# ScalarE's closing compares at every fourth slot, and zero products at the head of the first stage, in a GNN and expert kernel

**Profile.** How to read it: one execution, slowest core, us unless ns; L and a number is a source line. 1 busy time by engine, 2 the same in 40 slices (tenths; PEclk the granted TensorE clock), 3 DMA queues, 4 the chain that set the end, 5 groups by cost and what they waited for, 6 DMA issues and landing times. The chain is left out here.

```text
span 952.9 us, 17755 instructions
## 1 busy us (share of the span) xinstructions
PE 846.1 (89%) x4088; PEld 654.1 (69%) x4089; DVE 650.4 (68%) x1764; ACT 626.1 (66%) x1393; POOL 601.6 (63%) x615
## 2 busy tenths in 40 slices
PE   6988888878788888888888888979999999999997
PEld 3445666656566666665656655658888999999996
DVE  6856787877787787777777777755787455455553
ACT  4426777777787778877887788864545555555553
POOL 2327777777676667666766676508901577767765
PEclk9997999999999999999999999998999999999999
DMA  8547877777777777777767777714881344444444
GB/s 252 173 145 232 253 239 239 239 229 239 215 228 223 224 219 220 219 220 212 230 213 227 210 222 233 190 37 127 283 266 37 60 74 73 76 67 74 74 69 53
DMA packets 91000, 169.46 MB, mean 178 GB/s; under 512 B 17608, under 2 KB 56910, under 8 KB 90840
## 3 DMA queue, kind: packets, MB, share of 16 engines
q0 software_dynamic: 43696, 122.35, 47.2%
q1 hardware_dynamic: 46232, 44.79, 16.0%
q10 hardware_dynamic: 944, 0.92, 0.3%
HBM read 146.98 MB, written 21.43 MB: 177 GB/s over the span
## 5 line engine op out<-in xcount | busy, mean ns | idle before, releaser
L993 POOL DMA_INDIRECT gath<-q_rows,idx_t x408 | 389.4, 954 | 175.5 <-issue 87.4
L1060 DVE SCALAR_TENSOR_TENSOR h_lo<-bank,h_hi 128x512 fp32r<-128x512 f32 x327 | 219.8, 683 | 86.1 <-ACT h_hi L1242 85.9
L1242 ACT ACTIVATE h_hi<-bank 128x512 fp32r<-128x512 f32 x327 | 190.6, 598 | 95.5 <-issue 48.7
L1381 PE MATMUL bank<-p_hi,ohT 128*128 x287 | 126.5, 441 | 71.1 <-ACT bank L1223 44.0
L1223 ACT ACTIVATE bank<-gath 128x512 f32<-128x512 f32 x287 | 173.7, 605 | 5.1 <-DMA gath<-q_rows,idx_t 4.8
L1425 PE MATMUL agg_ps<-h_hi,oh 128*128 128x512 f32 x408 | 163.1, 400 | 2.6 <-DVE h_lo L1060 2.6
L1426 PE MATMUL agg_ps<-h_lo,oh 128*128 128x512 f32 x408 | 162.6, 399 | 0.0
L1381 PEld LDWEIGHTS bank<-p_hi,ohT 128*128 128x128 f32 x287 | 54.4, 190 | 128.7 <-issue 121.9
L1992 POOL DMA_INDIRECT out<-y_out,sca_i x56 | 92.9, 1659 | 41.3 <-issue 13.7
L1382 PE MATMUL bank<-p_lo,ohT 128*128 x287 | 114.3, 398 | 0.0
L2096 PE MATMUL bank<-tokT,fw_now 128*128 128x128 f32 x896 | 109.3, 275 | 0.8 <-ACT tokT L2052 0.8
(11 more groups left out here) (287 smaller groups left out, 1285.6 us busy)
## 6 DMA issues: line engine op xcount, KB each, us to landing
rows_sb<-rel_blocks SPq DMA_DIRECT2D x102, 128.0 KB, 4.0
fw<-in_L_ffn_W SPq DMA_DIRECT2D x16, 512.0 KB, 5.1
gath<-q_rows,idx_t POOLq DMA_INDIRECT x408, 4.1
q_rows<-q_buf SPq DMA_DIRECT2D x25, 256.0 KB, 2.5
out<-x_all SPq DMA_DIRECT2D x28, 128.0 KB, 4.2
x_all<-in_x SPq DMA_DIRECT2D x25, 128.0 KB, 2.4
xm_rows<-xt SPq DMA_DIRECT2D x25, 128.0 KB, 3.7
x_all<-in_x SPq DMA_DIRECT2D x2, 640.0 KB, 10.7
```

The source lines that it names most:

```text
L993: pool.indirect_dma_start(out=gath[:, j % RING, :], out_offset=None, in_=q_rows[:, :], in_offset=bass.IndirectOffsetOnAxis(ap=idx_t[:, j:j ...
L1060: dve.scalar_tensor_tensor(out=h_lo[:, j % LO_RING, :], in0=z_of(slot0, j), scalar=0.0, in1=h_hi[:, j % HI_RING, :].bitcast(F32), op0=ALU. ...
L1242: actv.activation(h_hi[:, j % HI_RING, :], z_of(slot0, j), ACT.Relu).then_inc(s_hi, 1)
L1381: pe.matmul(z, w, p_hi[:, tile, :], start=False, stop=True, skip_group_check=True)
```

**Timings so far.**

- time, median of 3 (lowest to highest): 960.06 us (957.4 to 961.09)
- profiled execution: time / span: 954.75 us / 952.9 us
- granted TensorE clock, mean: 0.986
- busy: PE / DVE / ACT / POOL: 846.1 / 650.4 / 626.1 / 601.6 us
- first stage: PE busy from 8 to 71 us: 58.1 of 63 us
- edge loop: PE busy from 200 to 300 us: 87.4 of 100 us
- DMA moved: 169.46 MB

**Task.**

```python
x = x + gnn(layernorm(x), ...)
def gnn(x, W1, b1, W2, b2, edge_index):
    src, tgt = edge_index
    x_i, x_j = x[tgt], x[src]
    feat = concatenate([x_i, x_j - x_i], axis=-1)       # 512 wide
    h = relu(feat @ W1 + b1)                            # 512 wide
    msg = h @ W2 + b2
    out = segment_sum(msg, tgt, num_segments=3125)
    deg = segment_sum(ones, tgt, num_segments=3125)
    return out / (deg + 1e-8)
x = x + ffn(layernorm(x), ...)                          # top 2 of 8 experts
```

**Patch.** ScalarE no longer closes behind every slot of the first pass: it does so behind the last slot of each group of four (and behind the last two slots of all), comparing the number of the group's first slot with that of the next slot. It loads the numbers at steps of four, five per 16 slots instead of 17, but for the last round. A tile between the first and the last that has fewer than four slots now raises the flag `unsorted`, which leads to further passes. In the first stage TensorE issues 18 zero products ahead of the first transpose and 3 behind it; the clearing of `zero_r` moves to the front of GpSimd's list; the count product and VectorE's part of it move back, behind Q's second product on TensorE; turns and roots change places a little.

```diff
+FIRST_WAKE, NEXT_WAKE = 18, 3
...
+        ROOTS_AT = {3: 2, 4: 4, 5: 7, 6: 14, 7: 16}
...
             def _(pool):
+                pool.memset(zero_r[:].bitcast(F32), 0.0).then_inc(s_bc, 1)
                 pool.memset(ones_mat[:], 1.0).then_inc(s_const, 1)
...
+                    then(dve.tensor_scalar(too_short[:, 2:NT], last_f[:, 1:NT - 1], float(GROUP), None, ALU.is_lt))
+                    now()
+                    then(dve.tensor_reduce(shortest[:, :], too_short[:, 2:NT], AX.X, ALU.max))
+                    now()
+                    then(dve.tensor_tensor(unsorted[:], unsorted[:], shortest[:, :], ALU.max))
                     now()
...
                 statistics(2)
+                invert(2)
                 count_firsts()
-                invert(2)
...
-                        if t == STATS_AT[k] + 1:
+                        if t == ROOTS_AT[k]:
                             invert(k)
...
                 normalise(1)
                 normalise(2)
+                turn(1)
+                turn(2)
                 root(2)
-                turn(1)
                 normalise(3)
                 for t in range(NT):
-                    if t + 2 < NT:
+                    if 2 < t + 2 < NT:
                         turn(t + 2)
...
+                def zero_products(n):
+                    for _ in range(n):
+                        pe.matmul(deg_ps[:, 1, :], zero_r[:], zero_r[:].unsqueeze(1).to_broadcast([P, KH, P]), start=True, stop=True)
+
+                pe.wait_ge(s_bc, 1)
+                zero_products(FIRST_WAKE)
                 pe.wait_ge(s_const, 4)
                 turn(0)
+                zero_products(NEXT_WAKE)
                 pe.wait_ge(s_w[1], 16)
                 for t in range(NT):
                     if t == 1:
                         turn(1)
                         turn(2)
+                    if t == 2:
                         pe.wait_ge(s_cnt, 1)
                         pe.matmul(deg_ps[0:NT, 1, 0:1], first_lt[0:ER, 0:NT], ones_mat[0:ER, 0:1], start=True, stop=True).then_inc(s_cnt_sum, 1)
-                    if t and t + 2 < NT:
+                    if t in (2, 3):
+                        turn(t + 1)
+                    if t > 2 and t + 2 < NT:
                         turn(t + 2)
                     product_q(t)
...
-        def load_tiles(engine, at, n):
+        def load_tiles(engine, at, n, step=1):
             _, vals = nc.values_load_multi_w_load_instructions(
-                tile_row[0:1, bass.ds(at, n)], engines=(engine,), min_val=0, max_val=NT - 1,
+                tile_row[0:1, bass.ds(at, n) if step == 1 else slice(at, at + (n - 1) * step + 1, step)], engines=(engine,), min_val=0, max_val=NT - 1,
...
+                def close_group(j, vals):
+
+                    if j == NS - 1:
+                        close(j - j % UNROLL, j % UNROLL, vals, last=True)
+                    elif j % GROUP == GROUP - 1 or j == NS - 2:
+                        close(j - j % UNROLL, j % UNROLL, vals, first=j // GROUP * GROUP % UNROLL)
+
-                def close(slot0, j, vals, last=False):
+                def close(slot0, j, vals, last=False, first=None):
...
-                    cur, nxt = vals[j], vals[j + 1]
+                    cur, nxt = vals[j if first is None else first], vals[j + 1]
...
-                        return load_tiles(mybir.EngineType.Activation, local0, UNROLL + 1)
+                            return load_tiles(mybir.EngineType.Activation, local0, UNROLL + 1)
+                        if slot0 + UNROLL >= NS:
+                            return load_tiles(mybir.EngineType.Activation, local0, UNROLL + 1)
+                        ends = range(0, UNROLL + 1, GROUP)
+                        return dict(zip(ends, load_tiles(mybir.EngineType.Activation, local0, len(ends), GROUP)))
...
-                        close(j - j % UNROLL, j % UNROLL, vals, last=j == NS - 1)
+                        close_group(j, vals)
```

More of the change, by code:

```diff
@@ L200, in build @@
         soonest = whole("soonest", [P, 1], F32, a_ctx)
+        too_short = whole("too_short", [P, 32], F32, a_ctx)
+        shortest = whole("shortest", [P, 1], F32, a_ctx)
         dense_i = whole("dense_i", [P, 2, EC], I32, a_ctx)
@@ L458, in _ @@
                     pool.memset(pad_i[0:1, k, :], -k).then_inc(s_const, 1)
-                pool.memset(zero_r[:].bitcast(F32), 0.0).then_inc(s_bc, 1)
                 pool.memset(tile_hot[:].bitcast(F32), 0.0).then_inc(s_bc, 1)
```

**Outcome.** Change in run time: -4.9%.

| | before | changed |
|---|---|---|
| median, 10 executions each (lowest to highest) | 958.45 us (952.62 to 961.09) | 911.22 us (907.96 to 913.13) |
| ratio, 95% interval | | 0.9512 [0.9489, 0.9536] |
| profiled execution: time / span | 954.75 / 952.9 us | 914.3 / 912.1 us |
| last Q product ends | 61.5 us | 58.9 us |
| first and last gather start | 66.3 and 615.4 us | 64.1 and 578.6 us |

A forecast was written before the change was run, and what follows sets the result against it. The prediction took GpSimd's gathers, one every 1.25 us, as the edge loop's floor, with ScalarE's regular stall holding it above. From 960 us it took 28 for the loop and 1.5 for the start: about 930 us, range 915 to 948.

The forecast's parts named there:

- What bounds the loop: Edge loop: GpSimd's gathers, every 1.25 us, are the highest floor, 457 of 500 us; the other 42 us come from stalls upstream.
- The cost of the loads: ScalarE, edge loop: five numbers instead of 17 cut 2.78 us to 0.8 us, 2.0 us in each of 25 rounds, 50 us.
- How much reaches the end: Edge loop: of some 45 us above GpSimd's floor, 28 us gained; evictions and the refill of added slots keep some.
- The end of the loop: Behind the last gather: the prediction's sum has no term for it.
- The first stage: Kernel's start: zero products may halve the first four Q products' 3.53 us, the first turn may wait; 1 to 2 us gained.
- Closing later costs nothing visible: Edge loop: closing a tile up to three slots later is free, as TensorE alternates two banks and tiles have four-plus slots.
- Fewer compares: ScalarE, edge loop: three of four compares go too; no size of its own given.

**Why the prediction was right in its mechanism and wrong in its size.**

Forecast: 930 us, 915 to 948. Measured: 911.22 us. The main cause of the gain is the removal of 12 of the 17 register loads that ScalarE made in every round of 16 slots (all but the last round): with the 17 loads put back alone the changed kernel took 954.2 us, and with ScalarE's part alone in the kernel before it took 914.65 us.

- **What bounds the loop: right.** The prediction said that GpSimd's gathers, one every 1.25 us, are the floor and that ScalarE's stall of 2.7 us per round keeps the loop above it. The changed kernel starts a gather every 1.264 us and no wait of GpSimd is longer than 0.3 us. With no loads at all the gathers still took 514.6 us. With 24 gathers left out the kernel took 902.66 us, so the gathers do hold the loop, if by some 10 us only; what stands next behind them stays open.
- **The cost of the loads: right for the cause, wrong for what stays.** The prediction scaled 2.78 us by 5/17 to 0.8 us. The idle times were 2.7, 1.04 and 0.2 us for 17, nine and five loads: 0.21 us each less a fixed part of 0.85 us, in which, as far as the traces tell, ScalarE still works off what it was given before. Five loads are all but free, and some 2.5 us per round of 16 slots came off ScalarE's visible standstill, not 2.0. The Trainium skill, page "Runtime: NRT & Kernel Launch", section "Instruction fetch mechanics", gives about 200 ns per register for the register loads that the runtime puts in, and the slope of 0.21 us for this kernel's own loads agrees.
- **How much reaches the end: the step that failed.** The prediction had some 45 us of GpSimd's waiting in the loop, and took 28 us of it for the kernel's time, because evictions and the refill of the added slots would "keep some". They kept nothing that shows: GpSimd's waits for VectorE's adds fell from 27.4 to 0.6 us, although the copies and clearings of the banks are all still there. The traces show 34.6 us between the first and the last gather, and by the medians the loads alone are worth 43.0 us (954.2 us with the 17 loads put back, 911.22 us without). The 45 us were too high in their turn: 407 intervals of 1.25 us are 509 us, and the gathers took 549.1 us, so 40 us were to be had; the first 42 gathers, up to 120 us, already ran near their full pace.
- **The end of the loop: a term put at nothing.** At the last gather 20 slots were still to be summed before, 15 after, and the way from there to the next stage went from 30.3 to 25.5 us. With the 17 loads put back alone it took 35.2 us, with 20 slots still to be summed, and the gathers 544.8 us: of what the loads cost in that trace, 30.3 us lie between the gathers and 9.7 us behind them. A loop that runs behind its gathers pays for that lag once more at its end.
- **The first stage: right in sign, perhaps somewhat too low.** Forecast 1 to 2 us. The first Q products took 1.96 instead of 3.53 us, the first turn came 0.7 us later, and the last Q product ended 2.6 us earlier; the kernel with and without that part differs by 3.4 us, which is no more than the comparison resolves. The zero products and the new order of that stage were not tried apart.
- **Closing later costs nothing visible: right in the loop, not at its end.** The kernel that compares behind every fourth slot with 17 loads took 954.2 us, no more than before. TensorE's sums kept ScalarE waiting for 3.1 us from 120 to 580 us; before, 6.6 us from 120 to 620 us stand under this name, but 5.2 us of them are two of the stalls at the loads, 22 us apart like the others, so the true wait was 1.4 us. In the last round the later closing comes just ahead of the 17 loads that stayed there, and TensorE stands 4.73 us where it stood 2.57 us before; that the closing is the reason was not tried by itself. The two stalls in the trace of before:

```profile
547.40 0.60 ACT L1242 ACTIVATE h_hi<-deg_ps 128x512 fp32r<-128x512 f32 x1 [2.40 <-PE agg_ps L1426]
...
592.05 1.08 ACT L1242 ACTIVATE h_hi<-bank 128x512 fp32r<-128x512 f32 x2 [2.80 <-PE agg_ps L1426]
```

- **Fewer compares: nothing that can be measured.** That same run bounds them, with the first stage, at 3.3 us by the medians. The same section of that page of the Trainium skill says that a taken branch whose target is not in the instruction window stops the engine for a fetch. By that rule the branches over the closing code could have made the stall; the stall of 2.7 us came back with the loads alone, 20 times in 450 us, while one of the queues that carry instructions moved 62 packets as in the changed kernel, and not 84 as before, so it is not theirs here.

Had the forecast let GpSimd fall to its floor, 960 - 45 - 1.5 gives 913.5 us. That this comes within 2.3 us of the measurement would be partly luck: the 45 us are more than the 34.6 us that the traces show between the gathers, and would stand in for the end of the loop, which the sum leaves out.

**What to carry to other kernels.**

Find the engine with the highest floor and count what it waits for; when, as here, a regular stall of another engine is the only long one upstream, reckon with all of that waiting going, and the lag at the loop's end too, rather than a share of it. A stall in the profile is what stands out over the work queued ahead of it, so scale the whole cost, not the visible part: a batch of loads cut to what the queue covers disappears. A second limit can lie close under the first: here 30 us less work for the new leader brought 8.6 us.

**What the runs showed of the hardware that was not expected.**

- Loading small numbers from on-chip memory to ScalarE's registers took 0.21 us for each (2.7, 1.04 and 0.2 us of idle time for 17, nine and five), while about 0.85 us of it did not show. Where ScalarE had first to wait for its own clearing of a bank, 17 loads showed as 3.79 us.
- A releaser in the profile can be a bystander: the same standstill is "issue" with 17 loads (but twice "PE agg_ps" from 120 to 620 us in the kernel before) and "PE bank" with nine.
- The 18 zero products took 6.56 us, 0.36 us each, and the Q products behind them ran at the pace of the warm stage from the start (1.96 us for four, against 1.88 us later); without them the first four took 3.53 us. The granted clock reads 1.00 in the first 24 us of both traces, so the level at which TensorE ran there is seen in the durations only.
- A standstill of TensorE came with a lower clock behind it. In the changed kernel TensorE stood 4.73 us at ScalarE's last 17 loads, and the products behind it took 0.63 instead of 0.40 us. The four other runs with these loads and the later closing show the same standstill and the same 0.63 us; without loads and compares there is neither. The kernel before stood 2.57 us there, and its granted clock fell too, to 0.53 from 640 to 650 us. The changed kernel's timeline, and then the busy times of two stretches (length, busy us of PE, PEld, DVE, ACT and POOL, granted clock, DMA share, GB/s):

```profile
591.86 0.39 PE L1457 MATMUL agg_ps<-h_lo,oh 128*128 128x512 f32 x1
596.98 0.79 PE L1456 MATMUL agg_ps<-h_hi,oh 128*128 128x512 f32 x1 [4.73 <-DVE h_lo L1080]
597.57 0.63 PE L1457 MATMUL agg_ps<-h_lo,oh 128*128 128x512 f32 x1
```

```profile
580.00:600.00 20.00, 13.23 (x49) 9.30 (x48) 10.61 (x19) 11.67 (x22) 0.00 (x0) 0.91 0.19 36
600.00:620.00 20.00, 19.57 (x94) 16.36 (x95) 9.76 (x51) 7.78 (x18) 15.21 (x24) 0.84 0.33 95
```

The same of the kernel without loads, for the whole of that time:

```profile
570.00:620.00 50.00, 46.34 (x225) 36.17 (x224) 31.80 (x108) 30.19 (x63) 32.74 (x44) 1.00 0.57 158
```

What the clock alone is worth in that kernel's 4.8 us was not measured.
